# A routing batch placed earlier in VectorE's order, in a fused RWKV block and mixture-of-experts kernel

## What was changed

On VectorE `placed` of batch 1 moves from behind the mix of chunk 6 to just behind the logits of chunk 4, ahead of the state scans of chunk 7. On TensorE `prefix` of batch 1 moves ahead of the second turn of chunk 6 (`turn2(6)`), the receptance of chunk 7 and a matmul of the shared expert. On GpSimd scatters 16 and 17 move ahead of `add_new(7)`, 18 just behind it, and 19 ahead of `residual(6)`. The bank pT is handed on in TensorE's order, so `turn2(6)` waits for the slots of batch 1 where it waited for the logits of chunk 4.

```diff
--- before.py
+++ after.py
@@ -659,8 +659,8 @@
             stats2(4); states(5); logits(2); maximum(6); carried(5); gaps(6); x3(3); mix(4); stats3(3)
             placed(v, 0, pT[:, PT_PREFIX]); one_over(5); output(5); weigh_v(6); stats2(5)
             states(6); maximum(7); carried(6); gaps(7); x3(4); mix(5); stats3(4); one_over(6); output(6)
-            logits(3); chosen(v, 1); stats2(6); weigh_v(7); logits(4); states(7); carried(7); x3(5); stats3(5)
-            mix(6); placed(v, 1, pT[:, PT_PREFIX]); one_over(7); output(7); shared_act(0, 0); logits(5)
+            logits(3); chosen(v, 1); stats2(6); weigh_v(7); logits(4); placed(v, 1, pT[:, PT_PREFIX]); states(7); carried(7); x3(5); stats3(5)
+            mix(6); one_over(7); output(7); shared_act(0, 0); logits(5)
             stats2(7); chosen(v, 2); shared_act(0, 1); x3(6); mix(7); stats3(6)
             shared_act(1, 0); placed(v, 2, pT[:, PT_PREFIX]); x3(7); shared_act(1, 1); stats3(7)
             shared_take(0); logits(6); shared_act(2, 0); shared_act(2, 1); logits(7); chosen(v, 3)
@@ -883,8 +883,8 @@
             shift0(7); deviation(2, "3"); deviation(7, "1"); residual(3); deviation(4, "2"); add_new(5)
             residual(4); deviation(3, "3"); scatter_rows(g, 0, 7); deviation(5, "2"); scatter_rows(g, 7, 9)
             add_new(6); scatter_rows(g, 9, 11); deviation(4, "3"); scatter_rows(g, 11, 13); residual(5)
-            scatter_rows(g, 13, 15); deviation(6, "2"); scatter_rows(g, 15, 16); add_new(7); deviation(5, "3")
-            residual(6); scatter_rows(g, 16, 23); deviation(7, "2"); scatter_rows(g, 23, 28); residual(7)
+            scatter_rows(g, 13, 15); deviation(6, "2"); scatter_rows(g, 15, 18); add_new(7); scatter_rows(g, 18, 19)
+            deviation(5, "3"); scatter_rows(g, 19, 20); residual(6); scatter_rows(g, 20, 23); deviation(7, "2"); scatter_rows(g, 23, 28); residual(7)
             scatter_rows(g, 28, 29); deviation(6, "3"); scatter_rows(g, 29, 36); deviation(7, "3")
             scatter_rows(g, 36, 64)
 
@@ -1057,7 +1057,7 @@
             hidden(4, 1); receptance(6); hidden(4, 2); turn3(3); rwkv(5); turn1(7); hidden(4, 3); keys(7)
             mixed_channels(4); turn2(5); values(7); router(3); hidden(5, 0); hidden(5, 1); shared_up(0, 0)
             hidden(5, 2); hidden(5, 3); rwkv(6); turn3(4); receptance2(5); router(4); mixed_channels(5)
-            turn2(6); receptance(7); shared_gate(0, 0); prefix(1); hidden(6, 0); hidden(6, 1); shared_gate(0, 1)
+            prefix(1); turn2(6); receptance(7); shared_gate(0, 0); hidden(6, 0); hidden(6, 1); shared_gate(0, 1)
             turn3(5); hidden(6, 2); hidden(6, 3); router(5); rwkv(7); shared_gate(1, 0); shared_up(0, 1)
             receptance2(6); mixed_channels(6); turn2(7); shared_back(0); prefix(2); hidden(7, 0); hidden(7, 1)
             shared_up(1, 0); hidden(7, 2); hidden(7, 3); shared_gate(1, 1); receptance2(7); mixed_channels(7)
```

## The program it belongs to

```python
x = ln(x, ln0); h = ln(x, ln1)                     # RWKV: time mixing
k, v, r = (mix(h, shift(h), m) @ W.T for m, W in ...)
x = x + (sigmoid(r) * wkv(k, v)) @ Wo.T            # wkv: a scan over the tokens
h2 = ln(x, ln2)                                    # channel mixing
kf = relu(mix(h2, shift(h2), cmk) @ Wfk.T) ** 2
x = x + sigmoid(mix(h2, shift(h2), cmk) @ Wfr.T) * (kf @ Wfv.T)
x = layernorm(x_in + x)

logits = (x @ Wr + br) / 1.5                       # experts
top_val, top_idx = top_k(logits, 2); top_w = softmax(top_val)
shared = geglu(x @ Ws1 + bs1) @ Ws2 + bs2
routed = sum_k top_w[k] * (geglu(x @ We1[e_k] + be1[e_k]) @ We2[e_k] + be2[e_k])
out = layernorm(x + shared + routed)
```

## The kernel as it stood

| | before |
|---|---|
| median of 3 runs | 462.2 us (461.94 to 462.28) |
| profiled execution, its time | 460.35 us |
| profiled execution, its span | 458.6 us |
| PE busy | 394.4 us (86%) |
| DVE busy | 313.6 us (68%) |
| ACT busy | 298.7 us (65%) |
| POOL busy | 254.9 us (56%) |
| scatters of the dispatch (L403), 64 | 63.3 us busy, mean 990 ns |

### Its profile

The page is one execution under the profiler, slowest core; times in us unless marked ns, Lnnn a source line. Parts: engine busy times, 40 slices in busy tenths (PEclk is TensorE's granted clock), DMA queues, the critical chain, the costliest instruction groups (busy, mean ns, idle before and its releaser), DMA issues.

```text
span 458.6 us, 10004 instructions
## 1 busy us (share of the span) xinstructions
PE 394.4 (86%) x2503; PEld 305.1 (67%) x2503; DVE 313.6 (68%) x1065; ACT 298.7 (65%) x715; POOL 254.9 (56%) x328
## 2 busy tenths in 40 slices
PE   0067888998989997999998699999999999999891
PEld 0023556666655673766444699999999998999840
DVE  4669899999998999653864266665556656655162
ACT  2376689988978766685421377777676776766055
POOL 3756666586647877787776044444444444444263
PEclk9997799999999998999999799999999999999997
DMA  5289900000001200111136266666666666664394
GB/s 156 87 177 362 286 1 0 1 1 2 0 2 35 101 26 7 48 40 43 55 105 250 82 226 237 231 243 225 242 235 235 239 218 240 243 232 175 106 341 121
DMA packets 51471, 64.86 MB, mean 141 GB/s; under 512 B 8924, under 2 KB 35292, under 8 KB 51416
## 3 DMA queue, kind: packets, MB, share of 16 engines
q1 hardware_dynamic: 46968, 54.85, 36.1%
q0 software_dynamic: 4448, 9.38, 6.2%
HBM read 21.65 MB, written 13.91 MB: 78 GB/s over the span
## 4 chain that ended last, share of the span: by engine, by line
PE 46%; DVE 21%; issue 10%; POOL 9%; SPq 6%; DMA 4%; ACT 3%; DVEq 0%; ACTq 0%; POOLq 0%
PE bank L1250 19%; PE bank L1268 9%; POOL dispatched_rows L403 6%; PE bank L981 4%; PE bank L963 3%; DVE bst L471 3%; DVE rec L551 3%; PE bank L914 2%; PE bank L915 2%; POOL frs L816 2%; PE bank L1242 2%; SPq L1095 2%; DVE pp L507 1%; SPq L1088 1%; SPq L1091 1%
## 5 line engine op out<-in xcount | busy, mean ns | idle before, releaser
L1126 POOL DMA_INDIRECT routed_rows<-yo,goes_to x75 | 71.8, 958 | 107.0 <-DVE yo L1166 104.1
L1250 PE MATMUL bank<-xT,w 128*128 128x128 f32 x900 | 116.9, 280 | 3.3 <-issue 1.7
L1250 PEld LDWEIGHTS bank<-xT,w 128*128 128x128 f32 x900 | 109.1, 195 | 5.7 <-issue 3.7
L1158 DVE SCALAR_TENSOR_TENSOR actT<-bank,tile_bias,gl 128x128 f32<-128x128 f32 x225 | 65.4, 345 | 29.3 <-PE bank L1250 15.5
L1203 ACT ACTIVATE gl<-bank,tile_bias 128x128 f32<-128x128 f32 x225 | 66.9, 365 | 22.3 <-PE bank L1250 22.1
L403 POOL DMA_INDIRECT dispatched_rows<-rows_all,slot_i x64 | 63.3, 990 | 18.6 <-issue 17.7
L1268 PE MATMUL bank<-we_sb,actT 128*128 x450 | 63.1, 276 | 1.3 <-DVE yo L1166 0.9
L1268 PEld LDWEIGHTS bank<-we_sb,actT 128*128 128x128 f32 x450 | 56.1, 192 | 2.5 <-issue 2.5
L1166 DVE SCALAR_TENSOR_TENSOR yo<-bank,goes,wb 128x128 f32<-128x128 f32 x75 | 26.3, 350 | 30.8 <-PE bank L1268 26.2
L1197 ACT ACTIVATE xT<-bank 128x128 f32<-128x128 f32 x75 | 20.8, 278 | 35.2 <-PE bank L1242 33.9
L963 PE MATMUL bank<-xk,wfk_sb 128*128 128x512 f32 x64 | 32.9, 625 | 5.3 <-DVE xk L568 4.5
(11 more groups left out here) (201 smaller groups left out, 767.8 us busy)
## 6 DMA issues: line engine op xcount, KB each, us to landing
w<-we_sb SPq DMA_DIRECT2D x75, 384.0 KB
x_all<-dispatched_rows SPq DMA_DIRECT2D x75, 68.0 KB, 2.0
we_sb<-we SPq DMA_DIRECT2D x1, 4608.0 KB
rows_all<-x SPq DMA_DIRECT2D x8, 256.0 KB, 2.9
x_all<-routed_rows SPq DMA_DIRECT2D x8, 256.0 KB, 4.8
rows_all<-routed_rows SPq DMA_DIRECT2D x8, 256.0 KB, 5.0
out<-x_all SPq DMA_DIRECT2D x8, 256.0 KB, 2.6
routed_rows<-yo,goes_to POOLq DMA_INDIRECT x75
```

The costliest lines, as they stand in the source:

```text
L1126: ng.indirect_dma_start(routed, bass.IndirectOffsetOnAxis(ap=goes_to[n // U % DB][:, n % U:n % U + 1], axis=0), yo[n % YO][:, :], None).th ...
L1158: nv.scalar_tensor_tensor(actT[n % UA][:, at], ps_a[j][:, 0:P], tile_bias[:, j, n:n + 1], gl[n % 2][:, at], ALU.add, ALU.mult).then_inc(s2 ...
L1250: return nt.matmul(to[:, 0:P], w1[m][:, off:off + P], xT[m][:, :], start=True, stop=True)
```

## Expected

The prediction took a relay of waits through VectorE to bound the kernel, not one engine's total. Scans 4.3 us later, 1.7 of them idle, less 0.3 won back from idle TensorE time, gave 466.2 us, range 463.6 to 468.2.

## On the chip

Run time went up by 1.1%.

| | before | after |
|---|---|---|
| median | 462.07 us (460.4 to 462.59, 8 runs) | 466.91 us (466.19 to 468.21, 7 runs) |
| ratio | | 1.0112, 95% interval 1.0095 to 1.013 |
| profiled execution, its time | 460.35 us | 466.35 us |
| profiled execution, its span | 458.6 us | 464.6 us |

The kernel became slower by 4.84 us; the interval of the ratio stands for 4.4 to 6.0 us. Both profiled kernels have 10004 instructions, and DVE's busy time stayed (313.6 us before, 313.5 us after): it is waiting and order that changed, not work. The profiled execution of the kernel before is about its fastest (460.35 against a median of 462.07 us), so the two traces lie 6.0 us apart and the medians 4.84.

What follows compares the result with a forecast made beforehand.

Steps and rivals of the forecast that it cites:

- VectorE sets the time in this stretch: From 158 us on the chain of waits runs through VectorE without a gap; TensorE stands idle for chunk 6's mixed input.
- 4.3 us on the delay of the scans: State scans of chunk 7: VectorE gets free for them at about 175.3 us, not 170.96, with 1.7 us of that idle.
- The prefix was taken to be there 0.8 us behind the mixed channels: TensorE, batch 1: mixed channels of chunk 5 end at 172.72 us, and the prefix is there near 173.5.
- The rest of the batch was taken as 1.8 us: VectorE's `placed` once the prefix is there: 179.39 to about 181.4 before, less some of the 0.93 us last copy.
- The last step of the sum: From scans to kernel end: the 4.3 us delay reaches the end, less 0.3 us won back from idle TensorE time.
- the forecast of 4.0 us: Whole kernel: 4.3 us of delay less 0.3 us won back, with 466.2 us expected.
- the second turn of chunk 6, now tied to the slots through its bank, adds nothing: On TensorE this turn waits for the slots until about 175.3 us, but not as long as the mix.
- earlier scatters buy nothing: On GpSimd, 28 scatters still stand behind chunk 7's deviation, which starts when its statistics end, so fewer ahead gain nothing.
- The strongest way to another end: TensorE's and GpSimd's gaps behind 180 us absorb the delay; two early scatters bring the last deviation sooner: 461 us (faster: 0.07).

## Afterwards

### Why the prediction was right, and which terms were off

The kernel became 4.84 us slower (466.91 against 462.07 us), because the routing batch was put on VectorE where VectorE's order was the chain that ended last, and because it had to wait there for TensorE: 2.1 us of work and 1.28 us of waiting put the scans of chunk 7 back by 3.43 us, and the lower clock that followed made it 4.42 us by GpSimd's last deviation (its last piece of a norm, ahead of its closing 28 scatters).

- That VectorE sets the time in this stretch was right. In the kernel before, VectorE waited for nothing from 158 to 187 us and TensorE waited 1.90 us for the mixed input of chunk 6; after the change it waited 4.42 us for the same operation. With VectorE's part of the change alone the kernel took 470.98 us, 9.1 us over before, and with all of the change except GpSimd's new order 466.53 us, 4.7 us over before.
- The prediction put 4.3 us on the delay of the scans, and it was 3.43 us: 2.1 us of work on the slots, 1.28 us of waiting for the prefix, and small remainders. Two terms of it were too large. The prefix was taken to be there 0.8 us behind the mixed channels, and VectorE went on 0.30 us behind them (169.85 + 3.82 = 173.67, then 173.97). The rest of the batch was taken as 1.8 us and took 1.36, for the last copy took 0.18 us in its new place and not 0.93. In the old place it ran beside GpSimd's residual and ended with it (181.59 and 181.56 us).
- The last step of the sum had the wrong sign. It gave 0.3 us back out of TensorE's idle time; instead 1.0 us more was lost there, and the prediction had no term for TensorE's clock. From VectorE's logits of chunk 4 to the last deviation on GpSimd it was 4.42 us longer, though the scans were only 3.43 us late. TensorE's longer wait was followed by a longer stretch at the lower of its two clock levels, 1.2 GHz: the granted clock was 0.50 from 184 to 189 us, where it had been 1.00, and the four hidden matmuls took 3.78 us and not 2.83. The Trainium skill, TensorE: Matmul & The Clock Gate, Part 1, has it that throttled is the engine's default and that activity lifts it; the trace agrees, as the clock fell after the engine had stood idle. With four extra matmul calls in that wait, whose result is overwritten, the changed kernel showed a clock of 1.00 and hidden matmuls of 1.98 us, and the last deviation came 1.72 us sooner behind the logits. Its time was 465.87 us, 4.0 over before, which the noise doesn't set apart from the change without them. That the forecast of 4.0 us lies so near to the 4.84 measured is in part luck: one miss was 0.9 us too much and the other 1.3 us too little.
- The clock isn't the main cause. With filler matmuls in both kernels their granted clock was 1.00 in the stretch, and the changed order was still 3.6 us slower in the traces (45.38 against 41.79 us from the logits to the last deviation) and in the times (4.02 us over before against 0.47, each uncertain by about 1 us). In the kernel before, the same filler brought 0.9 us in the trace and nothing that the times show (ratio 1.0006, 0.9985 to 1.0026).
- That the second turn of chunk 6, now tied to the slots through its bank, adds nothing was right for this change: its output was ready by about 177.7 us and the mix began at 182.42. It is not right for every order. With `placed` two steps later on VectorE, behind the scans, this turn waited 5.90 us for the slots and TensorE became the last to end; that kernel took 466.4 us, as slow as the change, with its last deviation 3.19 us and not 4.42 later behind the logits than before.
- That earlier scatters buy nothing was right. With GpSimd's order put back and the rest of the change kept, the time was 466.53 us, and the last deviation came 47.03 us behind the logits and not 47.10. GpSimd waits 1.03 us for the statistics ahead of that deviation in both kernels, and 28 scatters stand behind it in both. The strongest way to another end, that the gaps behind 180 us absorb the delay, did not come about.
- Only the wait could be undone cheaply. With the prefix one step earlier still on TensorE, ahead of the mixed channels of chunk 5, VectorE had it without waiting, the scans came 2.1 us late instead of 3.4, and the kernel took 462.99 us, ratio 1.002 (1.0 to 1.0039) to before. That is less than the 2.1 us of work left on VectorE's chain would add by themselves. The trace of that kernel shows the hidden matmuls (1.98 us) and the shared expert's behind them (1.02 us) at full clock, which the kernel before didn't have (2.83 and 1.92 us). 2.1 us less these 1.7 leave an estimate of 0.4 us, near the 0.9 measured. But the trace is of its slowest execution, in which the mixed channels ran at the lower clock and held VectorE for 1.28 us more, so how the work is paid back in the usual one is argued and not shown.

### What to carry to other kernels

Work moved forward to fill another engine's need can cost its full length where its new engine is on the chain, plus the wait for whatever it reads. Look up when the producer gets to it before placing the consumer: here, with the scatters at their old places, moving the producer ahead so that the 1.3 us of waiting went brought the kernel from 1.0097 to 1.002 of the time before, some 3.5 us, which is more than the wait itself. Price a delay of TensorE's input with its clock as well: look at the granted clock of the windows around the wait and at the same matmuls at either level. And where a bank is handed from stage to stage in TensorE's order, moving one stage makes the next one wait for the moved stage's reader.

### What the runs showed of the hardware

- Tiny VectorE operations can take as long as a large GpSimd operation beside them. An operation of 128x8 on two operands took 0.17 us alone and 1.03 us beside GpSimd's addition of 128x512, and the next 1.19 us in place of 0.21; each ended with one of the two additions. The Trainium skill, SBUF — State Buffer, Who interferes with whom, says that a VectorE instruction with two inputs in SBUF contends with a GpSimd one that reads SBUF, over a pair of ports that only one of them holds at a time; the trace agrees with it in these two operations. A copy of 128x16, with one input, took 0.93 us beside GpSimd's residual and 0.18 us without it; it too ended with the GpSimd operation, and more than that isn't shown of it.
- A fall of the clock can cost more than the wait ahead of it. In one execution TensorE stood idle for 1.98 us, the granted clock was then 0.54 from 174 to 179 us, and 32 matmuls that take 3.82 us took 6.56.
- Executions of one kernel differ by up to 4 us: 17 runs of the kernel before took 460.0 to 464.29 us. In the traces of the eight kernels, one each, with the same order of work up to there, a scan 100 us ahead of the change started between 70.16 and 71.33 us. Rows of two traces are best compared from a common event close ahead of the change.
